# Three single-head attention layers as one pipeline, with two further edits, in a graph-network and feed-forward kernel

## The edit

Three edits. First, the edge matrix is made in 2 runs of 100 windows instead of 5 of 40, with 10 row buffers instead of 8; ScalarE's loop over the runs is written out; and the last subtraction of a window (combine) comes two windows late across the end of a run instead of being brought to an end inside it. Second, in a node_phase with a layernorm the copies of the transposed features out of PSUM go from VectorE, where they stood behind all 25 normalizations, to ScalarE. Third, the three single-head layers become two phases. node_project_phase joins the layernorm, the transposes and the first projection block by block, and makes the projection weights of all three layers; the source scores are spread over all partitions by a matmul instead of a trip through DRAM. layers_phase runs all 75 blocks of the three layers in straight-line code: the Gelu, the transposes and the next layer's projection of a block are put between the transposes and products of the blocks that follow it. The mask has two buffers instead of three.

```diff
-RUN = 40
+RUN = 100
 RUNS = WIN // RUN
-assert RUNS * RUN == WIN and RUN % WPB == 0
+assert RUNS * RUN == WIN
 ET = -(-E // P)
...
-        SS, AHEAD, ROWS = 4, 3, 8
+        SS, AHEAD, ROWS, LATE = 4, 3, 10, 2
+        assert RUN % ROWS == 0 and RUN % SS == 0
...
-                    if j >= 2:
-                        combine(b, j - 2)
-                for j in range(RUN - 2, RUN):
-                    combine(b, j)
+                    combine(b, j - LATE)
             blocks(dve, windows)
+            for j in range(RUN - LATE, RUN):
+                combine(RUNS - 1, j)
...
-            with act.Fori(0, RUNS - 2) as i:
-                windows(i + 1, False)
...
-                    sp.wait_ge(s_mask, w + 1)
+                    sp.wait_ge(s_mask, w + 1 + LATE)
...
-            for b in range(NB):
-                dve.wait_ge(s_T, b + 1)
-                nc.vector.tensor_copy(xt[:, :, b * P:(b + 1) * P],
-                                      ps[b % 4][:, 0:2 * P].rearrange("p (k n) -> p k n", k=2)).then_inc(s_xt, 1)
+            if not layernorm:
+                for b in range(NB):
+                    dve.wait_ge(s_T, b + 1)
+                    nc.vector.tensor_copy(xt[:, :, b * P:(b + 1) * P],
+                                          ps[b % 4][:, 0:2 * P].rearrange("p (k n) -> p k n", k=2)).then_inc(s_xt, 1)
...
+                for b in range(NB):
+                    act.wait_ge(s_T, b + 1)
+                    nc.scalar.activation(xt[:, :, b * P:(b + 1) * P],
+                                         ps[b % 4][:, 0:2 * P].rearrange("p (k n) -> p k n", k=2), ACT.Copy).then_inc(s_xt, 1)
...
+def node_project_phase(nc, g, x_in, wx, hx, el, a):
...
+            def copy_h(b):
+                dve.wait_ge(s_h, b + 1)
+                nc.vector.tensor_copy(hx[:, b, :], psH[b % 2][:, 0:R1]).then_inc(s_hc, 1)
+            for b in range(NB):
+                nc.vector.tensor_scalar(xn[:, b, :], x[:, b, :], mv[:, b, 0:1], rs[:, 1, b:b + 1],
+                                        ALU.subtract, ALU.mult).then_inc(s_n, 1)
+                if b >= 4:
+                    copy_h(b - 4)
+            for b in range(NB - 4, NB):
+                copy_h(b)
...
+            def copy_x(b):
+                act.wait_ge(s_xT, b + 1)
+                if b >= 2:
+                    act.wait_ge(s_h, b - 1)
+                nc.scalar.activation(xT[:, b % 2, :, :].rearrange("p k n -> p (k n)"), psX[b % 2][:, 0:2 * P],
+                                     ACT.Copy).then_inc(s_xc, 1)
+
+            def copy_el(b):
+                act.wait_ge(s_e, b + 1)
+                w = min(P, NS - b * P)
+                e = psE[b % 2][:, 0:w]
+                nc.scalar.activation(el[:, 0, b * P:b * P + w], e, ACT.Copy)
+                nc.scalar.activation(el[:, 1, b * P:b * P + w], e, ACT.Copy, scale=SLOPE).then_inc(s_ec, 1)
+            for b in range(NB):
+                copy_x(b)
+                if b >= 3:
+                    copy_el(b - 3)
+            for b in range(NB - 3, NB):
+                copy_el(b)
...
+            def transpose_x(b):
+                pe.wait_ge(s_n, b + 1)
+                if b >= 2:
+                    pe.wait_ge(s_xc, b - 1)
+                for k in range(2):
+                    last = nc.tensor.transpose(psX[b % 2][:, k * P:(k + 1) * P], xn[:, b, k * P:(k + 1) * P], g["ident"][:, :])
+                last.then_inc(s_xT, 1)
+
+            def project(b):
+                pe.wait_ge(s_xc, b + 1)
+                if b >= 2:
+                    pe.wait_ge(s_hc, b - 1)
+                for k in range(2):
+                    last = nc.tensor.matmul(psH[b % 2][:, 0:R1], xT[:, b % 2, k, :], wx[0][:, k, :], start=k == 0, stop=k == 1)
+                last.then_inc(s_h, 1)
+
+            def spread_el(b):
+                pe.wait_ge(s_hc, b + 1)
+                if b >= 2:
+                    pe.wait_ge(s_ec, b - 1)
+                nc.tensor.matmul(psE[b % 2][:, 0:P], hx[:, b, D + 1:R1].broadcast_to([P, P]), g["ident"][:, :],
+                                 start=True, stop=True).then_inc(s_e, 1)
+            for b in range(NB + 2):
+                if b < NB:
+                    transpose_x(b)
+                if 1 <= b <= NB:
+                    project(b - 1)
+                if b >= 2:
+                    spread_el(b - 2)
...
+def layers_phase(nc, g, wx, hx, el, y_last, a):
...
+            for B in range(BLOCKS):
+                if B >= 2:
+                    sp.wait_ge(s_nm, B - 1)
+                b = B % NB
+                sp.dma_start(mask[:, B % 2, :], g["mask_dram"][b * P:(b + 1) * P, :]).then_inc(s_mask[B % 2], 16)
...
+            def copy_x(B):
+                dve.wait_ge(s_xT, B + 1)
+                if B:
+                    dve.wait_ge(s_h, B)
+                nc.vector.tensor_copy(xT[:, :, :].rearrange("p k n -> p (k n)"), psX[:, 0:2 * P]).then_inc(s_xc, 1)
+
+            def copy_h(B):
+                l, b = B // NB, B % NB
+                dve.wait_ge(s_h, B + 1)
+                nc.vector.tensor_copy(hx[1 - l % 2][:, b, :], psH[:, 0:R1]).then_inc(s_hc, 1)
+
+            def copy_el(B):
+                l, b = B // NB, B % NB
+                w = min(P, NS - b * P)
+                dve.wait_ge(s_e, B + 1)
+                e = psX[:, 2 * P:2 * P + w]
+                nc.vector.tensor_copy(el[1 - l % 2][:, 0, b * P:b * P + w], e)
+                nc.vector.tensor_scalar(el[1 - l % 2][:, 1, b * P:b * P + w], e, SLOPE, None, ALU.mult).then_inc(s_ec, 1)
+            for l in range(LAYERS):
+                following = l < LAYERS - 1
+                B0 = l * NB
+                maxima(B0)
+                maxima(B0 + 1)
+                for b in range(NB):
+                    if b + 2 < NB:
+                        maxima(B0 + b + 2)
+                    if following and b >= 2:
+                        copy_el(B0 + b - 2)
+                    if following and b >= 1:
+                        copy_x(B0 + b - 1)
+                    sums(B0 + b)
+                    rows(B0 + b)
+                    if following and b >= 1:
+                        copy_h(B0 + b - 1)
+                if following:
+                    copy_el(B0 + NB - 2)
+                    copy_x(B0 + NB - 1)
+                    copy_h(B0 + NB - 1)
+                    copy_el(B0 + NB - 1)
+
+        @block.scalar
+        def _(act):
+            def exps(B, j):
+                c = B % 3
+                if j == 0:
+                    act.wait_ge(s_nm, B + 1)
+                    if B >= 3:
+                        act.wait_ge(s_y, B - 2)
+                nc.scalar.activation(sc[:, c, halves[j]], sc[:, c, halves[j]], ACT.Exp, scale=-1.0,
+                                     bias=nm[:, c:c + 1], accum_out=den[:, c, j:j + 1]).then_inc(s_ex, 1)
+
+            def copy_out(B, gi):
+                n = B * 4 + gi
+                act.wait_ge(s_T, n + 1)
+                if n >= 2:
+                    act.wait_ge(s_mm, n - 1)
+                w = TG[gi] * P
+                nc.scalar.activation(pT[:, gi % 2, 0:w], psT[gi % 2][:, 0:w], ACT.Copy).then_inc(s_ev, 1)
+
+            def gelu(B):
+                act.wait_ge(s_y, B + 1)
+                nc.scalar.activation(yb[:, B % 2, :], yb[:, B % 2, :], ACT.Gelu).then_inc(s_g, 1)
+            for l in range(LAYERS):
+                following = l < LAYERS - 1
+                B0 = l * NB
+                exps(B0, 0)
+                exps(B0, 1)
+                for b in range(NB):
+                    for gi in range(4):
+                        copy_out(B0 + b, gi)
+                        if gi % 2 == 1 and b + 1 < NB:
+                            exps(B0 + b + 1, gi // 2)
+                        if gi == 1 and following and b >= 1:
+                            gelu(B0 + b - 1)
+                if following:
+                    gelu(B0 + NB - 1)
...
+            def transpose_x(B):
+                pe.wait_ge(s_g, B + 1)
+                if B:
+                    pe.wait_ge(s_xc, B)
+                    pe.wait_ge(s_ec, B)
+                for k in range(2):
+                    last = nc.tensor.transpose(psX[:, k * P:(k + 1) * P], yb[:, B % 2, k * P:(k + 1) * P], g["ident"][:, :])
+                last.then_inc(s_xT, 1)
+
+            def project(B):
+                l = B // NB
+                pe.wait_ge(s_xc, B + 1)
+                if B:
+                    pe.wait_ge(s_hc, B)
+                for k in range(2):
+                    last = nc.tensor.matmul(psH[:, 0:R1], xT[:, k, :], wx[l + 1][:, k, :], start=k == 0, stop=k == 1)
+                last.then_inc(s_h, 1)
+
+            def spread_el(B):
+                l, b = B // NB, B % NB
+                pe.wait_ge(s_hc, B + 1)
+                if B:
+                    pe.wait_ge(s_ec, B)
+                nc.tensor.matmul(psX[:, 2 * P:3 * P], hx[1 - l % 2][:, b, D + 1:R1].broadcast_to([P, P]), g["ident"][:, :],
+                                 start=True, stop=True).then_inc(s_e, 1)
```

(48 more changed lines are left out.)

428 lines of the change are left out of this document (198 added, 230 removed).

## What the kernel has to compute

```python
x = x + L0_gnn(layernorm(x))          # 8 heads
x = x + L0_ffn(layernorm(x))          # 16 experts, the best 2 of each node
x = x + L1_gnn(layernorm(x))          # three layers, below
x = x + L1_ffn(layernorm(x))

def gat_conv(x, src, dst, W, a_src, a_dst, b):
    h = x @ W
    alpha = leaky_relu((h @ a_src)[src] + (h @ a_dst)[dst], 0.2)
    ex = exp(alpha - segment_max(alpha, dst)[dst])
    w = ex / (segment_sum(ex, dst)[dst] + 1e-16)
    return segment_sum(h[src] * w[:, None], dst) + b

def L1_gnn(x):
    x = x / norm(x)
    for W, a_src, a_dst, b in layers:      # three
        x = gelu(gat_conv(x, src, dst, W, a_src, a_dst, b))
    return x
```

## Baseline

| | before |
|---|---|
| median of 3 runs | 4202.86 us (4200.39 to 4202.91) |
| the profiled execution, its time | 4204.3 us |
| the profiled execution, its span | 4202.6 us |
| TensorE matmul busy | 3401.9 us (81%) |
| VectorE busy | 2973.2 us (71%) |
| ScalarE busy | 2191.0 us (52%) |

### Its profile

The page is one execution under the profiler, slowest core; times in us unless marked ns, Lnnn a source line. Parts: engine busy times, 40 slices in busy tenths (PEclk is TensorE's granted clock), DMA queues, the critical chain, the costliest instruction groups (busy, mean ns, idle before and its releaser), DMA issues. The chain is left out here.

```text
span 4202.6 us, 68969 instructions
## 1 busy us (share of the span) xinstructions
PE 3401.9 (81%) x25428; PEld 2517.0 (60%) x25429; DVE 2973.2 (71%) x4545; ACT 2191.0 (52%) x3296; POOL 218.1 (5%) x212
## 2 busy tenths in 40 slices
PE   3555545888888888888845999579997999799799
PEld 1222224666666666666633566468876887688577
DVE  7999966999999999999944222456535653555556
ACT  2555525888888888888810111034433443344322
POOL 0000000000000000000001444100000000000010
PEclk9888877999999999999967999789998999899889
DMA  1222223111111411111045422242304230423120
GB/s 50 80 81 79 80 67 121 54 65 62 52 65 67 170 65 65 49 65 65 34 128 177 119 45 46 46 170 107 122 3 170 107 122 3 170 107 122 61 68 31
DMA packets 136520, 353.47 MB, mean 84 GB/s; under 512 B 28425, under 2 KB 106786, under 8 KB 118210
## 3 DMA queue, kind: packets, MB, share of 16 engines
q1 hardware_dynamic: 115548, 325.13, 21.8%
q0 software_dynamic: 13888, 20.07, 2.6%
q10 hardware_dynamic: 6822, 4.85, 0.4%
HBM read 284.73 MB, written 65.28 MB: 83 GB/s over the span
## 5 line engine op out<-in xcount | busy, mean ns | idle before, releaser
L959 PE MATMUL a_psO<-hx,a_probsT 128*128 128x256 f32 (+1 forms) x3750 | 874.2, 381 | 0.0
L1153 PE MATMUL hd_psT<-ident,hd_scores 128*128 128x128 f32 (+1 forms) x5000 | 739.4, 286 | 31.7 <-ACT hd_scores L1056 31.7
L1065 ACT ACTIVATE hd_probsT<-hd_psT 128x768 f32<-128x768 f32 (+1 forms) x800 | 648.8, 835 | 189.3 <-PE hd_psT L1153 188.3
L959 PEld LDWEIGHTS a_psO<-hx,a_probsT 128*128 128x128 f32 (+1 forms) x3750 | 679.9, 189 | 107.1 <-issue 25.7
L1101 DVE SCALAR_TENSOR_TENSOR hd_scores<-hd_el,hx 128x3136 f32<-128x3136 f32 x200 | 695.6, 3478 | 25.2 <-DMA hd_mask<-mask_dram 18.3
L1105 DVE CUSTOM_DVE_ANT_0 hd_scores<-hd_scores,hd_mask 128x3136 f32<-128x3136 f32 x200 | 684.1, 3420 | 8.6
L1167 PE MATMUL hd_psO<-hd_probsT,hx 128*32 128x128 f32 (+1 forms) x10000 | 583.5, 286 | 100.5 <-ACT hd_probsT L1065 99.6
L1153 PEld LDWEIGHTS hd_psT<-ident,hd_scores 128*128 128x128 f32 (+1 forms) x5000 | 545.3, 143 | 185.4 <-issue 183.2
L1056 ACT ACTIVATE hd_scores<-hd_scores,hd_negmax 128x1664 f32<-128x1664 f32 (+1 forms) x400 | 640.2, 1601 | 10.5 <-DVE hd_negmax L1105 10.4
L819 ACT ACTIVATE a_probsT<-a_psT 128x768 f32<-128x768 f32 (+1 forms) x300 | 251.4, 838 | 544.9 <-PE a_psT L940 544.7
L1167 PEld LDWEIGHTS hd_psO<-hd_probsT,hx 128*32 128x32 f32 (+1 forms) x10000 | 323.0, 110 | 299.7 <-ACT hd_probsT L1065 175.6
(11 more groups left out here) (253 smaller groups left out, 2913.3 us busy)
## 6 DMA issues: line engine op xcount, KB each, us to landing
a_mask<-mask_dram SPq DMA_DIRECT2D x75, 1568.0 KB, 6.5
hd_mask<-mask_dram SPq DMA_DIRECT2D x50, 1568.0 KB, 6.8
mask_dram<-logc SPq DMA_DIRECT2D x200, 196.0 KB, 1.9
moe_w<-in_L_ffn_w SPq DMA_DIRECT2D x48, 512.0 KB, 11.0
hd_el<-el_dram SPq DMA_DIRECT2D x5, 1568.0 KB, 10.8
hd_el<-el_slope_dram SPq DMA_DIRECT2D x4, 1568.0 KB, 13.9
x<-n_x SPq DMA_DIRECT2D x2, 3072.0 KB
n_x<-in_x SPq DMA_DIRECT2D x8, 640.0 KB, 7.1
```

The costliest lines, as they stand in the source:

```text
L959: last = nc.tensor.matmul(psO[k % 3][:, 0:D], probs, feats, start=tt == 0, stop=tt == sum(TG) - 1)
L1065: nc.scalar.activation(pT[:, gi % 2, 0:w], psT[gi % 2][:, 0:w], ACT.Copy).then_inc(s_ev, 1)
L1153: last = nc.tensor.transpose(psT[gi % 2][0:r, t * P:(t + 1) * P], sc[:, u % 3, c0:c0 + r], g["ident"][:, :])
```

## Forecast, written ahead of the run

TensorE was taken to set the pace inside layers and stand idle between them. Savings of 39 (layers, net), 25 (run ends), 21 (copies) and 8 us (first stage) sum to 93 us less: 4110 us, range 4080 to 4150.

## Timing with the edit

| | before | after |
|---|---|---|
| median of 4 runs | 4202.89 us (4200.39 to 4203.66) | 4101.73 us (4100.22 to 4102.09) |
| span of the profiled execution | 4202.6 us | 4100.4 us |
| TensorE matmul busy | 3401.9 us | 3400.7 us |
| VectorE busy | 2973.2 us | 2950.7 us |
| ScalarE busy | 2191.0 us | 2343.8 us |

The account below looks back on a forecast made before the run.

Parts of the forecast that it names:

- The boundaries between layers: Between two single-head layers: 62.4 us with TensorE idle shrink to 8 us; two boundaries give back about 109 us.
- The price in the layers: Transposes, projection and spread on TensorE inside the layers cost 1.45 us for each of 48 blocks, 70 us.
- The ends of the runs of windows: Edge matrix: three ends with VectorE waits of 1.50 and 6.13 us go, the rest drain shorter; 25 us less.
- The copies to ScalarE: Three node phases: 25 copies behind 25 normalizations overlap on ScalarE, about 7 us less each, 21 us in all.
- The stage ahead of the first layer: Before layer 1: overlapped copies and no DRAM trip give some 8 us, after three layers' weights and a colder clock.
- The strongest way to the other side: Gelu alternating with the exponential puts two 1.28 us table loads per block on TensorE's chain: 128 us, 4238 us; slower had 0.05.

## Looking back

### Why the prediction was right, and where it was not

The main cause of the 101 us: the serial phases between the three single-head layers are gone. Each of the two boundaries took 62.4 or 62.2 us, in which TensorE was busy for 37 us and waited for 25; now it takes 6.2 us, and its work costs some 33 us inside the layer. With the three layers alone put back to separate phases the kernel took 4153.4 us against 4101.7, so the pipeline is worth 51.7 us. With the edge matrix alone put back it took 4128.2 us (26.5 us), with the copies alone put back 4116.6 us (14.8 us). The three add up to 93.0; put back alone, the layers still had the copies on ScalarE in the layernorm ahead of them, which by the trace give 8.3 us more (87.8 us for that stretch against 96.1 before). That makes 101.3 us, and 101.2 were measured.

**The boundaries between layers** (from the last row operation of a layer to the first scores of the next) were forecast to shrink from 62.4 us to 8; they are 6.2 us. The forecast said that TensorE stands idle there; in the kernel before it is busy for 37.3 of the 62.4 us (its transposes, weights and 25 projections), at a mean granted clock of 0.77, and that work had to go somewhere. The forecast also counted a load of ScalarE's function table, 1.28 us, for the last Gelu. The trace has none there: the last Gelu of a layer follows another Gelu with only copies between, and its table is still loaded (the row operation starts at 3098.35, the Gelu at 3098.87).

**The price in the layers**, for the next layer's transposes, projection and spread of the scores put between a block's own matmuls, was put at 1.45 us for each of 48 blocks, 70 us in all. It is 1.36 us from block to block and 65.7 us in all, of which 63.0 lie between the blocks and nearly all the rest in the fill at the start of the layers, which moves by as much as 1.5 us from run to run. The forecast had read 0.88 us for a projection off one copy and the wait before it; it holds TensorE for 0.98 us, in the layers as in the phase before (25 in 24.55 us), and the transposes and the spread are shorter than the forecast had them (0.43 us together against 0.57). That it is paid in full, and not hidden, was the step that mattered, and it held: behind the fill of a layer TensorE is busy without a break, 320 of 320 us before and 340 of 340 after, at a granted clock of 1.00 (full speed, 2.4 GHz; the forecast had read 9 tenths off a digit that means 90% or more). With one small matmul done twice in each of 50 blocks the kernel took 4112.7 us, 11.0 more, and the blocks were 15.46 us apart instead of 15.24. So boundaries and layers together net 46.4 us where 39 were forecast; both terms were a little too pessimistic.

**The ends of the runs of windows** were forecast at 25 us; they gave 26.3 in the trace (1.0 of it ahead of the matrix) and 26.5 when 5 runs of 40 windows were put back. An end cost VectorE 1.50 us of waiting for ScalarE and some 6.2 us in which it waited for nothing that the profile shows; the windows themselves are 2.33 us apart either way. Three such ends are gone, and the one that is left inside the matrix has 5.1 us of the second wait and none of the first. No run here tested what fills the part that the profile does not explain. The Trainium skill, "Runtime: NRT & Kernel Launch", section "Instruction fetch mechanics", says that a taken branch to code outside the fetched pages stalls until the target has been fetched; the trace agrees as far as the wait stands at the loop's end and nowhere inside a run.

**The copies to ScalarE** are the step that failed. The forecast took 7 us off each of three layernorms, 21 us. Two gave 6.9 and 7.0 us, the one ahead of the router nothing (47.6 us before and after). There the sums and the normalized rows are also stored to DRAM, and that phase ends 18.2 us after the first normalization with the copies on either engine: 18.17 us with them on ScalarE, 18.16 with them put back on VectorE. With the copies on ScalarE the last of them ends 8.8 us before the next phase, while the DMA engines are 90% busy or more with the stores until 3.7 us before it. In the kernel before, VectorE's last copy ended only 0.9 us before the next phase, so it looked like the end of the path, but the store ended there too. The forecast took the lines of one layernorm, the third of four, which has no store, for the other three; the stores of the second were left out of it.

**The stage ahead of the first layer** was forecast at 8 us and gave 12.4, 8.3 of them by the copies alone and only 4.1 by joining the projection and dropping the trip through DRAM. The 8.3 were measured with the copies on ScalarE and the layers as separate phases: the stage was 87.8 us long, against 96.1 before and 83.7 with all three edits. The forecast had named the weights of three layers as a cost but not what they hold up: a square root on ScalarE stood behind all of them, and VectorE waited 11.43 us for it. With the weights loaded ahead of the nodes that wait is 0.29 us and the kernel takes 4094.3 us, 7.5 less; the stage itself is 5.9 us shorter. The colder clock that the forecast named as a cost is there, a granted clock of 0.68 over the stage before and 0.73 after, against 1.00 in the layers; what it costs was not tested.

**The strongest way to the other side**, that Gelu and exponential alternate in every block and the two table loads that this takes fall on TensorE's chain, 128 us in 50 blocks, did not come. With a plain copy in the place of the Gelu, and so without those loads, the kernel took 4101.4 us, 0.4 less, and the blocks stayed 15.24 us apart. ScalarE does both loads (1.28 us each) while TensorE multiplies the group before; at the copy behind the Gelu this uses up the 1.12 us for which ScalarE otherwise waits for TensorE. The Trainium skill, "ScalarE: Activation LUTs", section "What ACT_TABLE_LOAD costs", puts a change of tables at about 1283 ns for the load and 1380 ns more for a drain; the load agrees (1.28 us), the drain does not show: the load begins 0.02 us after the exponential ahead of it ends, and the Gelu starts 1.30 us after its load began. The Trainium skill, "ScalarE: Activation LUTs", section "Table sets: the hidden batching unit", advises to batch the calls by set; in this kernel not doing so costs nothing that the runs can tell from zero (0.4 us, with TensorE full and ScalarE not).

The sum came to 93 us against 101 because the term that was too large (7 us for the layernorm ahead of the router) was smaller than those that were too small (7 for the layers, 4 for the stage ahead of them, 1 for the runs, and 3 in the stretch of the 8 heads, which no edit touches). That it came so near is in part luck: misses of 7 and of some 15 us stood against each other.

### What to carry to other kernels

When the serial glue between two phases that are full on one engine is moved into them, the gain is the length of the glue minus the glue's time on that engine: price the second as fully paid (here 1.36 us a block for work of 1.41 us), so that what is won is the time in which that engine waits in the glue (25 us of each boundary here), and look at what the other engines do to see that they keep up. Before a copy is taken off an engine, look at every queue that ends the phase, the store to DRAM too: two ends that coincide look like one. And where a phase is joined with the preparation of several others, look for the short instruction on which everything waits (here a square root) and what stands before it in its engine's queue.

### What the runs showed of the hardware that was not expected

A run of windows that ends in a jump costs VectorE 5.1 to 6.5 us of idle time with no releaser in the profile: 6.1 to 6.5 with 40 windows in the body, 5.1 with 100. Not every jump shows this: the layers of the kernel before were loops of 3 blocks a turn, and no such wait stands in them; their blocks are 13.88 us apart across the turns as well. A change of ScalarE's table takes 1.28 us and the next instruction follows at once, and a Gelu that follows a Gelu with only copies between needs no load. A matmul that spreads one column over 128 partitions (a broadcast as the stationary operand, an identity as the moving one) costs a full TensorE 0.22 us. And from the first rows of a layer to its last the time is the same to 0.1 us in every run with the same work in it (332.2 us without the added work, 363.7 with it); what moves from run to run is the fill at the layer's start (25.1 to 26.6 us).
